# Ids in one transfer, gathered rows for all tiles, rings of three for tables, unrolled tile loops

## What was changed

One transfer brings the ids of the 15 gathered tables for all four tiles; `rows` has room for all tiles, with a semaphore for each tile and set, so that GpSimd waits for ids once and never for TensorE's reads. `table_sb` and `ids_sb` go from 11 buffers to rings of three, and the load of table i waits for all reads of table i-3. The loops over tiles 2 and 3 are unrolled on PE, ACT and DVE, that over tiles 1 to 3 on POOL.

```diff
-        id_part = [sb(f"id_part{h}", [TILE, b - a], i32) for h, (a, b) in enumerate(ID_PARTS)]
+        ids_all = sb("ids_all", [TILE, TILES, NG], i32)
-        table_sb = [sb(f"table_sb{i}", [TABLE_PARTS, CHUNKS, DIM]) for i in range(LOOKUPS)]
-        ids_sb = [sb(f"ids_sb{i}", [TABLE_PARTS, BATCH], i32) for i in range(LOOKUPS)]
+        table_sb = [sb(f"table_sb{i}", [TABLE_PARTS, CHUNKS, DIM]) for i in range(LOAD_AHEAD)]
+        ids_sb = [sb(f"ids_sb{i}", [TABLE_PARTS, BATCH], i32) for i in range(LOAD_AHEAD)]
-        rows = sb("rows", [TILE, NG, DIM])
+        rows = sb("rows", [TILE, TILES, NG, DIM])
 ...
-            load_ids_of_tile0(0)
+            sp.dma_start(ids_all[:], ids).then_inc(s_ids, 16)
 ...
             for i in range(1, LOOKUPS):
                 if i >= LOAD_AHEAD:
                     sp.wait_ge(s_low, i - LOAD_AHEAD + 1)
+                    sp.wait_ge(s_onehot, DVE_CHUNKS * (i - LOAD_AHEAD + 1))
+                    sp.wait_ge(s_distance, i - LOAD_AHEAD + 1)
                 load_table(i)
 ...
-                if i in IDS_AFTER:
-                    load_ids_of_tile(1, IDS_AFTER.index(i))
-            with sp.Fori(2, TILES) as t:
-                for h in range(2):
-                    load_ids_of_tile(t, h)
 ...
-            def gather_tile(t, first):
-                for h, (a, b) in enumerate(ID_PARTS):
-                    pool.wait_ge(s_ids[h], t * 16 + 16)
-                    for k, members in enumerate(SETS):
-                        ...
-                        if not first:
-                            pool.wait_ge(s_turned, sets_read)
-                            pool.reg_add(sets_read, sets_read, 1)
-                        for g in members:
-                            pool.indirect_dma_start(rows[:, g, :], ...)
+            def gather_tile(t):
+                for k, members in enumerate(SETS):
+                    for g in members:
+                        pool.indirect_dma_start(rows[:, t, g, :], None, tables[GATHERED[g]],
+                                                bass.IndirectOffsetOnAxis(ids_all[:, t, g:g + 1], 0))\
+                            .then_inc(s_gathered[t][k], 16)
 ...
-            with pool.Fori(1, TILES) as t:
-                gather_tile(t, first=False)
+            for t in range(1, TILES):
+                gather_tile(t)
 ...
-            with pe.Fori(2, TILES) as t:       # the same on ACT and DVE
+            for t in range(2, TILES):
```

More of the change, by code:

```diff
@@ L38 @@
 W1_AFTER, W2_AFTER = 8, 10
-IDS_AFTER = [4, 6]
 WARM_UP = 20
@@ L49 @@
 LATE_SETS = [list(range(a, min(a + GROUP, LATE))) for a in range(0, LATE, GROUP)]
-ID_CUT = GROUP * (len(SETS) // 2)
-ID_PARTS = [(0, ID_CUT), (ID_CUT, NG)]
 TILE_STEPS = [("turn", 0), ("turn", 1), ("layer2", 0), ("kept", 0), ("layer1", 0), ("turn", 2), ("layer1", 1),
@@ L79 @@
     assert [i for step, i in steps if step == "turn"] == list(range(len(SETS)))
-assert W1_AFTER < W2_AFTER < LOOKUPS and max(IDS_AFTER) < LOOKUPS
+assert W1_AFTER < W2_AFTER < LOOKUPS
 def first_sample(i):
@@ L143, in build @@
         y_ps = kept_ps[1][0:1, TILE:2 * TILE]
-        s_ids = [sem(f"s_ids{h}") for h in range(2)]
+        s_ids = sem("s_ids")
         s_dense = sem("s_dense")
@@ L152, in build @@
         s_out = sem("s_out")
-        s_gathered = [sem(f"s_gathered{k}") for k in range(len(SETS))]
+        s_gathered = [[sem(f"s_gathered{t}_{k}") for k in range(len(SETS))] for t in range(TILES)]
         s_identity = sem("s_identity")
@@ L191, in _ @@
         def _(sp):
-            def load_ids_of_tile0(h):
-                a, b = ID_PARTS[h]
-                sp.dma_start(id_part[h][:], ids[0, :, a:b]).then_inc(s_ids[h], 16)
             def load_table(i):
@@ L199, in load_table @@
                 if i > 0:
-                    sp.dma_start(ids_sb[i][:, a:], lookup_ids[i:i + 1, a:].partition_broadcast(TABLE_PARTS)
+                    sp.dma_start(ids_sb[i % LOAD_AHEAD][:, a:], lookup_ids[i:i + 1, a:].partition_broadcast(TABLE_PARTS)
                                  .rearrange("p o b -> p (o b)")).then_inc(s_lookup_ids[i], 16)
-                sp.dma_start(table_sb[i][:], tables[LOOKED_UP[i]].rearrange("(p c) d -> p c d", c=CHUNKS))\
+                sp.dma_start(table_sb[i % LOAD_AHEAD][:], tables[LOOKED_UP[i]].rearrange("(p c) d -> p c d", c=CHUNKS))\
                   .then_inc(s_table[i], 16)
-            def load_ids_of_tile(t, h):
-                a, b = ID_PARTS[h]
-                sp.wait_ge(s_ids[h], 16)
-                for k, members in enumerate(SETS):
[L209 to L212, removed]
-            load_ids_of_tile0(0)
+            sp.dma_start(ids_all[:], ids).then_inc(s_ids, 16)
             sp.dma_start(row_ids_sb[:], row_ids).then_inc(s_row_ids, 16)
@@ L217, in _ @@
             sp.dma_start(dense_rows[:], dense.rearrange("(j p) d -> p j d", p=TILE)).then_inc(s_dense, 16)
-            load_ids_of_tile0(1)
             sp.dma_start(late_id_sb[:], late_ids).then_inc(s_late_ids, 16)
@@ L248, in _ @@
                                pattern=[[-1, 128]], channel_multiplier=1).then_inc(s_identity, 1)
-            sets_read = pool.alloc_register("sets_read")
-            pool.reg_mov(sets_read, 1)
-            def gather_tile(t, first):
-                for h, (a, b) in enumerate(ID_PARTS):
-                    pool.wait_ge(s_ids[h], t * 16 + 16)
-                    for k, members in enumerate(SETS):
-                        if not a <= members[0] < b:
-                            continue
-                        if not first:
-                            pool.wait_ge(s_turned, sets_read)
-                            pool.reg_add(sets_read, sets_read, 1)
-                        for g in members:
[L264 to L268, removed]
+            def gather_tile(t):
[4 more added lines that the diff above has]
+                            .then_inc(s_gathered[t][k], 16)
+            pool.wait_ge(s_ids, 16)
+            gather_tile(0)
             pool.wait_ge(s_late_ids, 16)
@@ L282, in turn_set @@
                 members = SETS[k]
-                pe.wait_ge(s_gathered[k], t * (16 * len(members)) + 16 * len(members))
+                pe.wait_ge(s_gathered[t][k], 16 * len(members))
                 if not first or k >= 2:
@@ L286, in turn_set @@
                 for i, g in enumerate(members):
-                    last = pe.transpose(turned[k % 2][:, i, :], rows[:, g, :], identity[:])
+                    last = pe.transpose(turned[k % 2][:, i, :], rows[:, t, g, :], identity[:])
                 last.then_inc(s_turned, 1)
@@ L501, in split_high @@
                     act.wait_ge(s_kept_ps, i)
-                act.copy(high[i % 2][:], table_sb[i][:]).then_inc(s_high, 1)
+                act.copy(high[i % 2][:], table_sb[i % LOAD_AHEAD][:]).then_inc(s_high, 1)
             def one_hot(i):
@@ L513, in one_hot @@
                 for c in range(DVE_CHUNKS, CHUNKS):
-                    last = act.activation(distance[:, c - DVE_CHUNKS, a:], ids_sb[i][:, a:], ACT.Abs,
+                    last = act.activation(distance[:, c - DVE_CHUNKS, a:], ids_sb[i % LOAD_AHEAD][:, a:], ACT.Abs,
                                           bias=row_ids_sb[:, 1, c:c + 1])
@@ L568, in _ @@
             act.wait_ge(s_b2, 16)
-            with act.Fori(2, TILES) as t:
+            for t in range(2, TILES):
                 steps_of_tile(t, TILE_STEPS)
@@ L612, in split_low @@
                 dve.wait_ge(s_high, i + 1)
-                dve.tensor_tensor(low[i % 2][:], table_sb[i][:], high[i % 2][:].bitcast(fp32), ALU.subtract)\
+                dve.tensor_tensor(low[i % 2][:], table_sb[i % LOAD_AHEAD][:], high[i % 2][:].bitcast(fp32), ALU.subtract)\
                    .then_inc(s_low, 1)
@@ L621, in one_hot @@
                 for c in range(DVE_CHUNKS):
-                    dve.tensor_scalar(onehot[i % 2][:, c, a:], ids_sb[i][:, a:], row_ids_sb[:, 0, c:c + 1], None,
+                    dve.tensor_scalar(onehot[i % 2][:, c, a:], ids_sb[i % LOAD_AHEAD][:, a:], row_ids_sb[:, 0, c:c + 1], None,
                                       ALU.is_equal).then_inc(s_onehot, 1)
@@ L640, in _ @@
             steps_of_tile(1, SECOND_STEPS)
-            with dve.Fori(2, TILES) as t:
+            for t in range(2, TILES):
                 steps_of_tile(t, TILE_STEPS)
@@ L674 @@
         "dense": np.asarray(inputs["r_dense"]),
-        "ids": np.ascontiguousarray(np.asarray(inputs["ids"])[:, GATHERED].reshape(TILES, TILE, NG)),
+        "ids": np.ascontiguousarray(np.asarray(inputs["ids"])[:, GATHERED].reshape(TILES, TILE, NG).transpose(1, 0, 2)),
         "lookup_ids": np.ascontiguousarray(np.asarray(inputs["ids"])[:, LOOKED_UP].T),
```

## The program it belongs to

```python
e = jnp.stack([tbl_0[ids[:, 0]], tbl_1[ids[:, 1]], ..., tbl_25[ids[:, 25]]], axis=1)   # 512 x 26 x 128
T = jnp.concatenate([r_dense[:, None, :], e], axis=1)                                   # 512 x 27 x 128
Z = jnp.einsum('bnd,bmd->bnm', T, T)
z = Z[:, iu0, iu1]                                                                      # 351 pairs
h = jnp.concatenate([z, r_dense], axis=1)
h = jnp.maximum(h @ W_top1 + b_top1, 0.0)     # 479 -> 512
h = jnp.maximum(h @ W_top2 + b_top2, 0.0)     # 512 -> 256
y = h @ W_top3                                # 256 -> 1
```

## Where the time went without the edit

| | before |
|---|---|
| time, median of 3 runs | 143.9 us (143.45 to 144.06) |
| profiled execution's span | 142.3 us |
| busy PE / DVE / ACT / POOL | 101.2 / 62.5 / 79.7 / 67.5 us |
| chain that ended last: DMA, of which tables / ids of tiles | 42% of the span; 35% / 6% |
| the same chain: gathers on POOL, L264 | 15% |
| gathers at L264 | 60 of 985 ns; idle for 34.6 us in all before them, until ids landed |
| moved by DMA | 14.71 MB, mean 103 GB/s |
| one table / ids of one lookup, spread over partitions | 500 KB / 187.5 KB (250 KB for the first three) |
| layer 1 weights | 1280 KB, 23.2 us from issue to landing |
| products of tile 1 / 2 / 3 start | 90.6 / 107.1 / 125.8 us |

### Profiler output for the unedited kernel

The page is one execution under the profiler, slowest core; times in us unless marked ns, Lnnn a source line. Parts: engine busy times, 40 slices in busy tenths (PEclk is TensorE's granted clock), DMA queues, the critical chain, the costliest instruction groups (busy, mean ns, idle before and its releaser), DMA issues.

```text
span 142.3 us, 3745 instructions
## 1 busy us (share of the span) xinstructions
PE 101.2 (71%) x1536; PEld 91.0 (64%) x1536; DVE 62.5 (44%) x174; ACT 79.7 (56%) x149; POOL 67.5 (47%) x74
## 2 busy tenths in 40 slices
PE   5707968598193936006899989659969459899594
PEld 5506756478083936006799979439967259898592
DVE  3344656548293637034698930077002930018300
ACT  4313280839566360080982989556992693946621
POOL 1577877876078728700000007777777777300000
PEclk9999999869997799655589999995999856999999
DMA  2544444444344469833373301122122222100000
GB/s 51 147 152 157 163 160 156 166 162 167 130 159 163 148 209 220 183 133 135 128 207 135 114 12 37 54 66 54 51 49 59 56 55 55 37 0 5 0 0 1
DMA packets 8107, 14.71 MB, mean 103 GB/s; under 512 B 3105, under 2 KB 5129, under 8 KB 7968
## 3 DMA queue, kind: packets, MB, share of 16 engines
q1 hardware_dynamic: 5790, 9.83, 20.8%
q0 software_dynamic: 2176, 4.46, 11.8%
q10 hardware_dynamic: 130, 0.26, 0.7%
HBM read 14.54 MB, written 0.00 MB: 102 GB/s over the span
## 4 chain that ended last, share of the span: by engine, by line
DMA 42%; POOL 15%; SPq 13%; issue 11%; PE 7%; DVE 5%; ACT 4%; POOLq 1%; DVEq 0%; ACTq 0%
DMA table_sb<-table 35%; POOL rows L264 15%; DMA id_part<-ids 6%; SPq L202 4%; SPq L232 3%; DVE low L613 3%; ACT high L502 2%; SPq L200 2%; DMA rows<-table,id_part 2%; SPq L231 2%; PE turned L328 1%; ACT pairs L455 1%; POOLq L98 1%; DVE pairs L455 1%; PE kept_ps L361 1%
## 5 line engine op out<-in xcount | busy, mean ns | idle before, releaser
L264 POOL DMA_INDIRECT rows<-table,id_part x60 | 59.1, 985 | 51.6 <-DMA id_part<-ids 34.6
L405 PE MATMUL kept_ps<-onehot,high 125*128 125x384 f32 (+1 forms) x88 | 24.4, 430 | 11.9 <-ACT high L502 11.9
L502 ACT CAST high<-table_sb 125x1024 fp32r<-125x1024 f32 x11 | 11.5, 1045 | 34.5 <-DMA table_sb<-table 34.5
L622 DVE TENSOR_SCALAR onehot<-ids_sb,row_ids_sb 125x384 fp32r<-125x384 int32 (+1 forms) x77 | 27.9, 433 | 4.5 <-DMA row_ids_sb<-row_ids 3.5
L405 PEld LDWEIGHTS kept_ps<-onehot,high 125*128 125x128 f32 x88 | 18.7, 229 | 14.7 <-ACT high L502 13.5
L613 DVE TENSOR_TENSOR low<-table_sb,high 125x1024 fp32r<-125x1024 f32 x11 | 13.5, 1225 | 28.5 <-ACT high L502 28.5
L376 PE MATMUL gram<-vectors 128*27 128x27 f32 x1024 | 13.6, 202 | 14.7 <-ACT vectors L555 8.4
L376 PEld LDWEIGHTS gram<-vectors 128*27 128x27 f32 x1024 | 11.6, 113 | 16.6 <-issue 14.6
L455 ACT COPY pairs<-folded 27x64 f32<-27x64 f32 (+1 forms) x64 | 15.1, 235 | 11.5 <-DVE folded L595 10.8
L408 PE MATMUL kept_ps<-onehot,low 125*128 125x384 f32 (+1 forms) x88 | 20.4, 376 | 0.0
L408 PEld LDWEIGHTS kept_ps<-onehot,low 125*128 125x128 f32 x88 | 17.8, 211 | 1.7
(11 more groups left out here) (49 smaller groups left out, 84.3 us busy)
## 6 DMA issues: line engine op xcount, KB each, us to landing
table_sb<-table SPq DMA_DIRECT2D x11, 500.0 KB
ids_sb<-lookup_ids SPq DMA_DIRECT2D x8, 187.5 KB
w_sb<-w SPq DMA_DIRECT2D x1, 1280.0 KB, 23.2
rows<-table,id_part POOLq DMA_INDIRECT x60, 3.5
w_sb<-w SPq DMA_DIRECT2D x1, 512.0 KB, 15.5
ids_sb<-lookup_ids SPq DMA_DIRECT2D x2, 250.0 KB
dense_rows<-dense SPq DMA_DIRECT2D x1, 256.0 KB, 9.4
ids_sb<-lookup_ids ACTq DMA_DIRECT2D x1, 250.0 KB
```

What stands on the lines that cost most here:

```text
L264: pool.indirect_dma_start(rows[:, g, :], None, tables[GATHERED[g]], bass.IndirectOffsetOnAxis(id_part[h][:, g - a:g - a + 1], 0))\
L405: pe.matmul(out, high[i % 2][:, c, :], onehot[i % 2][:, c, a:], start=(c == 0), stop=False)
L502: act.copy(high[i % 2][:], table_sb[i][:]).then_inc(s_high, 1)
L622: dve.tensor_scalar(onehot[i % 2][:, c, a:], ids_sb[i][:, a:], row_ids_sb[:, 0, c:c + 1], None, ALU.is_equal).then_inc(s_onehot, 1)
```

## Measured

The edit cost 3.1% of the run time.

The changed kernel took 148.1 us (147.3 to 149.0) beside 143.95 us (143.45 to 144.06) before: a ratio of 1.031, with an interval of 1.025 to 1.037. It is slower by 4.2 us. The profiled execution took 148.71 us, its span is 146.9 us.

What follows compares the result with a forecast made beforehand. Tables bound the kernel to about 85 us, then the ScalarE and TensorE cycle, with gathers for tile 3. Sum: 143.9 - 2.0 (earlier rows) + 2.2 (delayed tables) = 144.1 us, range 141.2 to 147.2.

Steps and rivals of the forecast that it cites:

- The bound ahead of 85 us: Up to about 85 us, loaded lookup tables bound the kernel; each high part starts when its table lands, the last at 82.57 us.
- the exposed price: Early gathers beside the last tables and layer 1 weights delay the last table, which is waited for: 2.2 us.
- the price of 2.2 us: From 60.7 to 82.57 us, tables fall from 130 to about 110 GB/s: 4 us fully felt, about half taken.
- the engines aren't full: Reason for taking half the 4 us slowdown: the same row reaches 220 GB/s with gathers running.
- The gain of 2.0 us in tiles 2 and 3: Gathers following at once end TensorE's 1.99 us wait for rows in tile 3; tile 2 gains nothing; 2.0 us saved.
- strongest way to the other side: Tables don't feel the gathers, and tile 3 gets its clock back, another 0.6 us: 141.3 us; no separate chance given.
- Tile 2 was called no gain: In tile 2 ScalarE idles only 0.19 us before the last step ahead of the pairwise products, ended by layer 1.
- The rings of three: Their waits cost nothing: reads of lookup i-3 end about when the wait already there does.
- The largest chance, 0.43: Chance that the changed kernel is slower by over 0.5%; faster by over 0.5% had 0.37, within 0.5% had 0.20.

## Looking back

### Why the prediction was wrong

**What the change does to the time, and the main cause.** The change moves 26 gathers ahead of the last table's landing, and they delay the tables that the kernel is waiting for: the high part of the last one starts at 88.7 us instead of 82.6. With the gathers of tiles 2 and 3 held back until that table had landed, and all else of the change kept, it started at 83.5 us and the kernel took 143.75 us against 143.7 before; and the kernel before with nothing but 18 gathers added beside the tables took 147.9 us. The slowdown of 4.2 us is the delay of the loads by early gathers, plus time that TensorE lost at half clock, less what early rows save later.

**The bound ahead of 85 us, and the exposed price: right in kind.** The prediction said that tables bound the kernel up to about 85 us, that early gathers would slow them, and that the delay of the last table is not hidden. All of this is in the trace.

**The step that failed: the price of 2.2 us, halved because "the engines aren't full".** The prediction took the tables to fall from 130 to 110 GB/s over 22 us, which is 4 us, and halved it because one slice reached 220 GB/s. Measured, the last high part was 6.2 us late, and 5.2 us behind that of the kernel with the gathers held, which differs from the changed one in nothing else (four kernels with 38 gathers ahead of it had that start at 80.8 to 83.5 us, so each of these is good to about 1.5 us). The unhalved rate was right. These are the eighth high part in the kernel before, in the changed one, and in the changed one with the gathers held:

```profile
60.90 1.04 ACT L502 CAST high<-table_sb 125x1024 fp32r<-125x1024 f32 x1 [7.22 <-DMA table_sb<-table]
```

```profile
63.11 1.04 ACT L473 CAST high<-table_sb 125x1024 fp32r<-125x1024 f32 x1 [6.51 <-DMA table_sb<-table]
```

```profile
62.69 1.04 ACT L475 CAST high<-table_sb 125x1024 fp32r<-125x1024 f32 x1 [5.85 <-DMA table_sb<-table]
```

From there to the last one it took 21.7 us before and 25.6 us after, a factor of 1.18, and 130/110 is 1.18. The other 2.2 us had come up by the eighth high part. They go with tile 1's gathers, which no longer pause for ids at 35 to 39 us and at 50 to 52 us: with tile 2's and 3's held, the eighth high part was 1.8 us late as well, though the last one only 1.0. The prediction left that out.

**Why the engines had no room.** The 220 GB/s did not mean room for the tables. The loads of 125 partitions showed a mean DMA share of 0.30, that of 5 full engines of 16; the 220 came while the weights were loaded, whose 128 partitions spread over more (share 0.83). Cutting each load in 112 and 13 partitions raised the first lookups' rate from about 150 to 240 GB/s, gathers included, at a DMA share of 9 tenths, and took the kernel before from 143.7 to 129.0 us, which shows that the tables' own engines were the limit. A gather keeps each engine busy for about 0.24 us on the mean of the 16 (the gathers' queue has 10.9% of 16 engines over 146.9 us, for 68 gathers). If the tables' five are full, that is what each early gather costs them, an estimate: 26 times 0.24 is 6.2 us, and 5.2 to 6.2 were measured; for the 18 added gathers it gives 4.3 us, and 3.7 was measured. It is argued and not shown; with 15 early gathers, tile 3's alone held back, the last high part was 4.6 to 5.6 us late where the estimate gives 3.6.

**A cost that was missed: TensorE at half clock.** Between the last high part and tile 1's products the kernel after needs 9.4 us, before 8.0. TensorE had idled 3.34 us for the table; the windows of the kernel before and then of the kernel after over this stretch, and after that over the layer 2 behind tile 3's products, show the granted clock in the column behind the busy times:

```profile
83.60:90.60 7.00, 5.65 (x43) 5.43 (x44) 1.23 (x1) 6.94 (x10) 4.11 (x5) 1.00 0.12 28
```

```profile
89.80:98.10 8.30, 8.26 (x39) 8.05 (x39) 1.23 (x1) 6.96 (x8) 3.64 (x4) 0.64 0.14 40
...
133.80:137.20 3.40, 3.40 (x18) 3.40 (x19) 2.27 (x10) 2.07 (x9) 0.00 (x0) 0.57 0.00 0
```

It is 1.00 before and 0.64 after, so most of the stretch ran at 1.2 GHz instead of 2.4; the eight high products took 2.93 us against 1.67. At the end the clock is low again: 0.57, and layer 2 took 3.5 us where it took 2.0 before, so that the last stage is 1.6 us longer. A stall of 1.16 us in tile 3's products came ahead of it, but the stall is not enough to bring it:

```profile
128.63 2.04 PE L341 MATMUL h_ps<-h,w_sb 128*128 128x128 f32 x16
```

```profile
132.37 1.41 PE L347 MATMUL gram<-vectors 128*27 128x27 f32 x98 [1.16 <-issue]
133.71 3.49 PE L312 MATMUL h_ps<-h,w_sb 128*128 128x128 f32 x16
```

The first line is the kernel before, the two others the kernel after. The stall is the unrolled code's, and three other kernels with it (the loops unrolled alone, the gathers of tiles 2 and 3 held, those of tile 3 held) stalled at the same place for 1.5 to 1.9 us, ran this layer 2 in 2.05 us and had a last stage of 16.4 to 16.9 us, against 16.5 before. With the loops unrolled alone the kernel took 144.3 us, a ratio of 1.0046 (1.0012 to 1.0081), so the unrolling is worth 0.6 us by the medians, 1.2 at most by the interval; what lowered the clock at the end of this execution is not shown. The prediction gave neither the clock nor the unrolling a term on the side of the costs.

**The gain of 2.0 us in tiles 2 and 3: right in kind, too small.** The stages were 1.1 and 3.4 us shorter, 4.5 together. For tile 3 the prediction took only TensorE's wait of 1.99 us for rows; the clock that comes back with it stood in its strongest way to the other side, at 0.6 us, and not in the sum. In the kernel before, layer 2 ahead of tile 3's products took 3.6 us at half clock, and 1.95 us after, which was on ScalarE's path (it waited 2.24 us for it). Tile 2 was called no gain and had 1.1 us: of these, 0.8 are the first 186 products of tile 1, which took 2.61 us before and 1.78 after, at a granted clock of 1.00 in both.

**The rings of three: right.** Alone they took 143.8 us, a ratio of 1.001 (0.998 to 1.004).

**The sum.** Forecast: 2.0 off, 2.2 on. In the trace: 4.5 off, and 6.2 + 1.4 + 1.6 = 9.2 on. The price of the loads was the term most in error, by 4.0 us, and with its own unhalved 4.0 the sum would have been 145.9 us. Price and gain as measured, without the clock, make 145.6 us (143.9 - 4.5 + 6.2), which the range of 141.2 to 147.2 still holds; the last 3.0 us, for which the prediction had no term, carry the profiled execution beyond it. The largest chance, 0.43, stood on slower by over 0.5%, which came; the forecast itself said 144.1 us, and 148.1 were measured.

### What to carry to other kernels

Work that waits for an idle engine is not free to move forward if its transfers meet those on the critical path: ask what the critical transfers run on, not how much the core can move. Where transfers queue up and the DMA share still stands at a fraction such as 0.3, look at the partition count of the loads: a cut of 125 partitions into 112 and 13 was worth 14.7 us here, more than three times what the whole change moved. Read a shift of a start off one execution only as far as kernels that should agree do agree: here that was 1.5 us. Don't halve a slowdown read off two neighbouring slices because a third slice, with another kind of transfer, is faster.

### What the runs showed of the hardware

- Loads of 125 partitions filled a mean share of 0.30 of the DMA engines at 108 GB/s; with 112 of the 125 in one transfer, the first lookups ran with a share of 9 tenths and about 240 GB/s.
- Gathers of 64 KB beside the loads of 125 partitions delayed them: 26 more, with all else alike, moved the start of the last high part by 5.2 us (83.53 to 88.74 us), 18 more by 3.7 us (82.57 to 86.26 us).
- After TensorE had waited for the last table, the granted clock up to tile 1's products was 1.00 where the wait was 0.66 or 1.32 us, 0.76 where it was 2.07 or 2.86 us, and 0.64 where it was 3.34 us (one execution of each of five kernels).
- Unrolling two passes of a loop made the kernel 0.5% slower by the medians (ratio 1.0046, 1.0012 to 1.0081). The Trainium skill, page "Runtime: NRT & Kernel Launch", section "Instruction fetch mechanics", says that taken branches can force a fetch and that kernels therefore prefer full unrolling. Here the unrolling brought nothing: tile 3's products ran without a stall in the loop's second pass and stalled 1.49 us in straight code. The queue that brings instructions went from 9 packets to 12, as part 3 of the page of the kernel with the loops unrolled alone shows below; that these fetches are the stalls is not shown.

```profile
q8 instruction: 12, 0.20, 0.6%
```
